# Attention layer on one core: self and value products moved ahead of the first scores, scores nine steps behind the maxima

**Trace summary.** One profiled execution on the slowest core, in us unless ns is written; L12 is line 12 of the kernel. 1 busy time (PEld: TensorE's weight loads), 2 busy tenths in 40 slices (PEclk: granted clock), 3 DMA queues, 4 the chain that ended last, 5 costly groups with the idle time before them and its releaser, 6 DMA issues.

```text
span 241.9 us, 4780 instructions
## 1 busy us (share of the span) xinstructions
PE 179.5 (74%) x1677; PEld 136.0 (56%) x1677; DVE 117.8 (49%) x337; ACT 114.9 (48%) x268; POOL 74.1 (31%) x109
## 2 busy tenths in 40 slices
PE   3771986989979779996999649949951005999990
PEld 2321955767645545653567347948751004999990
DVE  6455391566873631431153598396367101455530
ACT  3664142578757677761555506301374001455550
POOL 8996002000700040000200370070256740155553
PEclk9976595899999799997999959977995555899997
DMA  4455354560000440250000893000000229100000
GB/s 125 112 135 169 101 173 113 155 182 3 7 3 1 144 128 3 84 166 16 3 3 0 297 313 87 0 0 3 0 3 0 87 87 299 42 25 24 24 9 0
DMA packets 21085, 18.91 MB, mean 78 GB/s; under 512 B 4029, under 2 KB 18608, under 8 KB 21062
## 3 DMA queue, kind: packets, MB, share of 16 engines
q1 hardware_dynamic: 19606, 16.86, 23.3%
q0 software_dynamic: 896, 1.59, 1.9%
q10 hardware_dynamic: 560, 0.16, 0.3%
HBM read 8.54 MB, written 4.03 MB: 52 GB/s over the span
## 4 chain that ended last, share of the span: by engine, by line
PE 51%; DMA 15%; SPq 10%; DVE 9%; ACT 4%; issue 4%; POOL 4%; ACTq 0%; DVEq 0%; POOLq 0%
SPq L398 9%; PE ps L1052 6%; PE ps L1039 6%; PE ps L907 5%; DMA t_Ks<-t_parts 5%; PE ps L863 5%; DMA t_Qs<-t_negmT 5%; DVE t_Qs L1565 4%; PE ps L628 4%; PE ps L843 3%; POOL z_dram L606 3%; PE ps L829 3%; PE ps L694 2%; PE ps L731 2%; PE ps L666 2%
## 5 line engine op out<-in xcount | busy, mean ns | idle before, releaser
L1347 ACT ACTIVATE t_v_pad<-ps,t_b_tile 128x128 f32<-128x128 f32 x60 | 17.1, 368 | 33.2 <-PE ps L1039 33.2
L1436 DVE TENSOR_REDUCE t_mx<-ps 128x4 f32<-128x512 f32 x32 | 21.8, 688 | 20.8 <-PE ps L694 20.7
L1189 ACT ACTIVATE t_P<-ps 128x512 f32<-128x512 f32 x32 | 19.1, 603 | 15.3 <-PE ps L832 14.9
L907 PE MATMUL ps<-t_ema,t_Qs 128*128 128x128 f32 x128 | 19.2, 317 | 8.4 <-DVE t_Qs L1565 8.4
L907 PEld LDWEIGHTS ps<-t_ema,t_Qs 128*128 128x128 f32 x128 | 18.6, 230 | 10.5 <-DVE t_Qs L1565 9.4
L1157 ACT ACTIVATE t_P<-ps 128x512 f32<-128x512 f32 x32 | 18.9, 605 | 10.1 <-PE ps L717 5.3
L611 POOL DMA_INDIRECT out_dram<-t_v_pad,t_Qs x15 | 15.1, 1008 | 25.9 <-DVE t_v_pad L1710 25.3
L1565 DVE SCALAR_TENSOR_TENSOR t_Qs<-t_v_pad,t_mod,t_blend 128x128 f32<-128x128 f32 x48 | 19.4, 478 | 0.2
L563 POOL TENSOR_SCALAR t_rstd<-t_mv 128x4 f32<-128x4 f32 (+2 forms) x5 | 1.4, 276 | 55.9 <-DVE t_mv L1505 55.9
L694 PE MATMUL ps<-t_Ks,t_Qs 96*128 96x128 bf16 x128 | 13.9, 237 | 6.0 <-DMA t_Ks<-t_parts 5.3
L1039 PE MATMUL ps<-t_zsT,t_late 128*128 128x128 f32 x120 | 17.7, 296 | 0.2 <-DVE t_zsT L1706 0.2
(11 more groups left out here) (266 smaller groups left out, 376.3 us busy)
## 6 DMA issues: line engine op xcount, KB each, us to landing
t_Qs<-t_parts SPq DMA_DIRECT2D x24, 128.0 KB
t_Ks<-t_parts SPq DMA_DIRECT2D x24, 128.0 KB
t_Ks<-in_L_ffn_W_dram SPq DMA_DIRECT2D x1, 2048.0 KB, 9.6
z_dram<-t_empty_row SPq DMA_DIRECT2D x1, 1935.0 KB, 8.3
t_Qs<-z_dram SPq DMA_DIRECT2D x1, 1032.0 KB, 7.9
t_Qs<-z_dram SPq DMA_DIRECT2D x1, 645.0 KB, 5.5
t_rows<-in_fside_BxSxS_dram SPq DMA_DIRECT2D x2, 256.0 KB, 3.1
t_x_tok<-in_x_dram SPq DMA_DIRECT2D x2, 256.0 KB, 3.6
```

Source lines behind the costliest of these rows:

```text
L907: m = pe.matmul(ps[group][:, i * T:(i + 1) * T], Gb[:, b % NG, d, :], ema[:, 1 + d, :], start=(d == 0), stop=(d == ND - 1))
L1189: act.activation(P[:, (UNITS + u) % 3, :], ps[u % 4][:, :], ACT.Sigmoid, scale=SCALE).then_inc(window_scores_read, 1)
L1436: dve.tensor_reduce(mx[:, b, 4 * g:4 * g + 4], MAX_BANKS[u % 2][:, :].rearrange("p (j t) -> p j t", j=4), AX.X, ALU.max).then_inc(max_scor ...
```

**Old kernel.**

| what | us |
|---|---|
| median of 3 runs | 240.85 |
| lowest and highest of them | 239.74, 242.25 |
| the profiled execution | 243.61 |
| span of the profiled execution (first to last instruction) | 241.9 |

**Task.**

```python
query = seq2 + b_self
key = concatenate([seq1 + b_prev, seq2 + b_self], 1)
value = concatenate([seq1, seq2], 1)
q, k, v = (query @ Wq + bq), (key @ Wk + bk), (value @ Wv + bv)      # cut into heads
score_prev = einsum('bhqd,bhkd->bhqk', q, k[:, :, :l1]) * SCALE      # masked by seq_len1
score_self = (q * k[:, :, l1:]).sum(-1, keepdims=True) * SCALE       # one score per query
weights = softmax(concatenate([score_prev, score_self], -1))
attn = einsum('bhqk,bhkd->bhqd', weights[..., :-1], v[:, :, :l1]) + weights[..., -1:] * v[:, :, l1:]
```

**Change tried.** It takes the table `PREPARE` out. The seven products that it placed in turns 0 to 9 are issued by PE before turn 0, behind the self-key product of half 0, in the order vp 0, ks 1, vs 0, vp 1, vs 1, self 0, self 1; their PSUM banks are set by hand. `prodT` gets a half more, VectorE makes both self products one after the other before the turns, and copies the second self sum out in turn 2. ScalarE copies all four value banks out before the turns. The lags of scores, values and what follows them grow by one, and PE turns a shift behind the scores of its turn and ahead of the values, no longer at the turn's end.

```diff
-        prodT = sb("prodT", [128, HT])
+        prodT = sb("prodT", [128, 2, HT])
...
-        LAG_SCORES, LAG_VALUES = 8, 10
-        LAG_PVTR, LAG_OUT = 12, 15
+        LAG_SCORES, LAG_VALUES = 9, 11
+        LAG_PVTR, LAG_OUT = 13, 16
...
-        PREPARE = {0: "self_0", 1: "vp_0", 2: "vs_0", 3: "ks_1", 7: "self_1", 8: "vp_1", 9: "vs_1"}
...
-                 ("kT_1", 3), ("ks_0", 7)]
+                 ("kT_1", 3), ("ks_0", 7), ("vp_0", 6), ("vs_0", 4), ("ks_1", 3), ("vp_1", 5), ("vs_1", 2),
+                 ("self_0", 6), ("self_1", 7)]
         alternating = []
         for t in range(TURNS):
-            if t in PREPARE:
-                alternating += [PREPARE[t]]
...
-                    m = pe.matmul(bank_of(name)[:, i * H:(i + 1) * H], prodT[:, i * T:(i + 1) * T], heads[:],
+                    m = pe.matmul(bank_of(name)[:, i * H:(i + 1) * H], prodT[:, half, i * T:(i + 1) * T], heads[:],
...
                 if u == 0:
-                    job_wait_read(pe, "qT_1")
-                    job_wait_read(pe, "kT_1")
+                    job_wait_read(pe, "vs_1")
+                    job_wait_read(pe, "ks_1")
...
                 if u == 0:
-                    job_wait_read(pe, "trS2_1")
-                    job_wait_read(pe, "trX_1")
+                    job_wait_read(pe, "vs_0")
+                    job_wait_read(pe, "vp_1")
...
             project_self_k(0)
+            project_prev_v(0)
+            project_self_k(1)
+            project_self_v(0)
+            project_prev_v(1)
+            project_self_v(1)
+            sum_self(0)
+            sum_self(1)
...
             for t in range(TURNS):
                 if t < UNITS:
                     scores_max(t // G, t % G)
-                if t in PREPARE:
-                    prepare(PREPARE[t])
                 if t % G == 2:
                     weight_job(t // G)
                 u = t - LAG_SCORES
                 if 0 <= u < UNITS:
                     scores(u // G, u % G)
+                if t >= NEGM_AT and t % G == 0 and t <= UNITS:
+                    turn_shift(t // G - 1)
                 u = t - LAG_VALUES
                 if 0 <= u < UNITS:
                     values(u // G, u % G)
...
-                if t >= NEGM_AT and t % G == 0 and t <= UNITS:
-                    turn_shift(t // G - 1)
...
+            evac_prev_v(0)
+            evac_self_v(0)
+            evac_prev_v(1)
+            evac_self_v(1)
             act.wait_ge(tau_abs, 1)
...
             for t in range(TURNS):
-                for half, name in ((int(n[-1]), n[:2]) for n in (PREPARE.get(t - 1),) if n):
-                    if name == "vp":
-                        evac_prev_v(half)
-                    if name == "vs":
-                        evac_self_v(half)
...
-                if half:
-                    job_wait_read(dve, "self_0")
-                job_read(dve.scalar_tensor_tensor(prodT[:], bank_of(name)[:, 0:HT], cols[:, BK:BK + 1], whole(0, half),
+                job_read(dve.scalar_tensor_tensor(prodT[:, half, :], bank_of(name)[:, 0:HT], cols[:, BK:BK + 1], whole(0, half),
...
             self_product(0)
+            self_product(1)
...
-                if t == G:
-                    self_product(1)
-                if t == 2 * G:
+                if t == 2:
                     self_scores(1)
```

More of the change, by code:

```diff
@@ L792, in weight_job, with project_prev_v, project_self_v @@
                     spread_blend(1)
[L794 to L802, removed]
+            def project_prev_v(half):
+                job_wait_read(pe, f"trX_{half}")
+                if half == 0:
                     pe.wait_ge(ld_wv, 16)
[L804 to L807, removed]
+                four_batches(f"vp_{half}", half, xT, wqkv[:, 2, :])
+            def project_self_v(half):
+                job_wait_read(pe, f"trS2_{half}")
+                four_batches(f"vs_{half}", half, s2T, wqkv[:, 2, :])
             transpose_inputs(0)
```

**Outcome.** Change in run time: -3.1%.

The changed kernel takes 233.81 us in the median of four runs (232.32 to 235.23), against 241.55 (239.74 to 242.52) for the kernel before beside it: a ratio of 0.9687, 95% interval 0.9593 to 0.9781. The gain is clear of the spread: over all experiments the change was run ten times, from 231.10 to 235.23, and the kernel before 49 times, from 239.74 to 256.67. Forecast were 234.1, range 230.5 to 239.7. The profiled execution took 235.23, its span 233.5 us.

A forecast was written before the change was run, and what follows sets the result against it. Up to y0T of half 0, PE's order and each shift's sending time were taken as the bound. Gain 6.2 at batch 2, less 0.7, plus 1.2, is 6.7: 240.85 - 6.7 = 234.1 us, range 230.5 to 239.7.

The forecast's parts named there:

- The moved products: Seven products behind the self-key product of half 0 take 7.3 us at 2.4 GHz; first maxima start at 25.1.
- Shift 0: First shift copy, ahead of the first scores: takes 5.1 us, lands at 34.9 to 35.0, a gain of 2.2.
- Shift 1 is turned before PE stops: Ahead of the first scores: PE turns shift 1 before stopping for shift 0, no longer behind the first scores.
- First scores to batch 2: Stretch of 16.1 us falls to 11.1 plus 1.0 for half clock; batch 2 scores at 47.1, gaining 6.2.
- Shift 3 meets the clearing: Before batch 3: shift 3's copy meets the 1.9 MB z_dram write, lands at 53.3; 0.7 lost, gain 5.5 left.
- the write stays where it is: SP's clearing of z_dram keeps its time, issued at 44.71 and landing at 53.0, as nothing in SP's list waits.
- rival 1: Shift 3 is not held: 0.7 comes back and turns may give all 2.0 of waits; 232.6 us, chance 0.12.
- Batch 3 to y0T: Stretch of 15 us before: 1.2 of 2.0 us of waits taken back, VectorE next to be late; gain 6.7.
- After y0T: From y0T of half 0 to the end, the chain was taken as unchanged by the change, counted from y0T.
- Rival 2: Shift 2 still meets the clearing, lands at 53.3, batch 2 gains nothing; only 1.2 left: 239.6 us, chance 0.12.
- Rival 3: The moved products run at 1.2 GHz: first unit at 31.7, batch 2 at 54.7; 242.2 us, chance 0.10.
- Rival 4: Gap fills, but later turns are VectorE's and waits return under another name; gain 4.2, 236.6 us, chance 0.16.

The follow-up runs named there:

- before_fill: Kernel before with five unread products behind the self-key product of half 0, where PE idled; no job moved: median 243.69 us, ratio 1.0045.
- fill_window_late_weights: Change plus idle products in six early turns, two weight jobs a job later, and six idle products ahead of the window scores: median 229.52 us, ratio 0.9392.
- lag_turn_only: Kernel before with lags 9, 11, 13, 16 and the shift turned ahead of the values; seven products stay in turns: median 240.36 us, ratio 0.9899.
- block_only: Change with lags back at 8, 10, 12, 15 and the shift turned at the turn's end; seven products stay moved: median 243.48 us beside 244.06.
- block_lag: Change with the shift turned at the turn's end again, longer lags kept: median 233.27 us, ratio 0.9621.
- block_turn: Change with lags back at 8, 10, 12, 15, shift still turned ahead of the values: median 241.77 us, ratio 0.9899.
- fill_turns: Change with an idle product of 192 columns behind the maxima of turns 1, 2, 3, 5, 7 and 8: median 236.44 us, ratio 0.9678.

**Why the prediction was right, point by point.**

**The moved products: right.** First maxima forecast at 25.1, found at 24.48 and 25.8. The seven took 6.54 and 6.94 where 7.3 was taken, although the first group ran partly (1.46 us) or wholly (1.86) at half clock; the others stand about 0.9 apart, not 1.13. For the rest the clock was the one that was taken.

**Shift 0: right direction, term mis-sized.** Landing at 35.0 was forecast, with 5.1 for the copy. It took 3.39 and 3.52 in the two profiles of the change and landed at 32.44 and 33.86; in the other kernels with the block it was between 2.7 and 3.8. The first scores of the change came at 33.1 and 34.4. In the change something else had the last word: PE turns shift 1 ahead of the first scores and waits for its maxima. "Shift 1 is turned before PE stops" was priced at nothing; it is the new 0.78.

**First scores to batch 2: 12.1 forecast, 12.14 and 13.5 found.** The sum of removed work and waits held: batch 2 gained 8.2 and 5.5 in the two profiles, around the 6.2 forecast. That it is this and not the clock in the gap is what before_fill shows. But the 12.14 hides two errors that cancel. With the clock full, fill_window_late_weights needs 8.70 with one weight job less; that job took 1.55 in the change (40.67 to 42.22 of the chain), so the stretch would need some 10.3 at full clock by this estimate, where 11.1 was taken, and the half clock cost nearer 1.9 than the 1.0 that was added.

**Shift 3 meets the clearing: the slow copy is right, the loss of 0.7 is not.** The step was "the write stays where it is". It moved: 45.84 in the first profile, 43.5 in the second. In the first the copy slipped out ahead of it, and batch 3 stood at 50.97, 1.7 ahead of the due time that I had. In the second, shift 3 went out at 47.66, met the write and took 4.89; but it landed at 52.55, and PE came to batch 3 by its own work at 53.71, so that this agrees with the forecast 53.3 by chance. From batch 2 to batch 3 it is 5.77 in both, against 5.57 before: the 0.7 was lost in neither, and on this step rival 1 was right.

That a copy sent early in the write is slowed is well supported. In twelve of the fourteen profiles one was sent in it before 50; sent anywhere from 45.47 to 48.23, these took 4.9 to 6.8 us and landed at 52.1 to 53.7, nine of them on the chain, as 45.47 + 6.62 in lag_turn_only and 48.23 + 5.29 in block_only. With the write gone, the copy of that time took 2.1. They do not land exactly with the write: four of them came 1.3 to 2.1 ahead of its landing. Why they are slow is not shown by any run. The Trainium skill (DMA: Bandwidth & Descriptors, section Queues, rings and completion order) says two things that bear on it: that an engine goes round its queues, which stood behind rival 1, and that the write which raises a DMA's semaphore lands only after every earlier write of the same DMA engine, whatever its queue. By the second alone, the data of a copy could be there early and only its semaphore late. The trace of the kernel before speaks against that as the main cause. These are its DMA packets from 47.4 to 51.4, then from 51.4 to 52.6 (queue, number, MB, share; q1 carries SP's copies, and each copy of a shift shows as 32 packets of q10; rows marked instruction are not copies of the program):

```profile
q1 hardware_dynamic: 1296, 1.34, 106.0%
q14 instruction: 2, 0.02, 1.1%
...
q1 hardware_dynamic: 107, 0.07, 23.6%
q8 instruction: 1, 0.02, 4.9%
q10 hardware_dynamic: 32, 0.00, 2.3%
```

For four us after its issue at 47.37 no packet of the copy moved, neither data nor semaphore, while 1296 of SP's queue did; all 32 came when the write was nearly through, and the copy landed at 53.33. So it is the copy as a whole that waited, and no turn of ScalarE's queue is seen in these four us. What held it there stays open.

**Batch 3 to y0T: right.** 1.2 of 2.0 was to be taken back; 13.5 in both profiles against 15.2 (58.95 to 74.14) is 1.7. The waits of the earlier trace rows went and VectorE became the next to be late, as was written, though in the turn of the shift. block_only, with both waits back and 15.2, and block_lag, with neither and 13.0, show that this part is the lag's.

**After y0T: the assumption failed, the sum held within 2 us.** From y0T to the end 167.8 before, 169.0 and 165.3 in the two profiles of the change. But "the change leaves as it is" priced a longer pause at nothing. PE waits ahead of the window scores for their stacking, first before, then after:

```profile
89.32 0.38 PE L829 MATMUL ps<-t_bandb,t_identb 128*128 128x512 bf16 x1 [1.39 <-DMA t_Ks<-t_parts]
...
80.76 0.58 PE L829 MATMUL ps<-t_bandb,t_identb 128*128 128x512 bf16 x1 [4.04 <-DMA t_Ks<-t_parts]
```

The second profile of the change has 3.36 there. Behind the pause the change runs at 0.56 from 80.76 to 84.00, where the kernel before has 1.00 from 89.30 to 92.00. From y0T to the first stacking issue of half 1 it is 23.9 before and 26.3 and 26.9 in the change: 2.4 to 3.1 of the gain went here. What gave it back behind that, 1.2 in one profile and 5.5 in the other, is not shown. So gains of 9.6 and 6.9 at y0T became 8.4 and 9.4 at the end, and 7.7 in the medians, for 6.7 forecast. That the forecast lies 0.3 from the median is partly luck: shift 0, shift 3, the half clock and the window's pause erred to different sides, and the kernel before stood at 241.55 beside the change, not at 240.85.

**The rivals.** Rival 1 was right on shift 3, and the turns gave 1.7 of its 2.0. Rival 2 (batch 2 held by the clearing) was not seen, as shift 2 went out at 39.30. Rival 3 (the block at 1.2 GHz) was not either, but for the block's first group: what falls at half clock is the stretch behind the block. Rival 4 (waits under another name) is half there, as the 1.7 for VectorE, but did not eat the gain.

**What to carry to other kernels.**

Independent products that stand among paced turns are worth moving into an idle stretch ahead of them: not because the stretch is filled, but because they and their waits leave the turns. Change the lag together with such a move and try the next value too: nine was right here, eight brought waits back and a wide spread, ten made new waits. Before sending a small copy that others wait for, look for a big write near it: sent during one of 1.9 MB, a copy of 4 KB took 4.9 to 6.8 us here, and 2.1 with the write moved away.

**What was not expected of the hardware.**

The half clock is not tied to the pause that started it: PE stayed at 0.50 through five fully busy us (block_turn, 65 to 70), and the change, which closed the gap, had it from 25 to 39 instead. A few idle products between the first maxima kept it full from 24 to 31 (fill_turns), and together with later weights to 62. At the end this is worth little by itself: the ratio of 0.9511 just touches the change's interval, and the median is no better than the change's. With the window's pause filled too it is 0.9392, which is clear of the change. A filler is not enough where PE then meets a late load: fill_turns waited 3.6 for one in its profile, and its ratio is no better than the change's. Why the clock holds in one execution and not in another of the same kernel stays open.
